# A two-hop graph kernel: twelve instead of sixteen adjacency blocks above the diagonal summed while the matrix streams in

**Profile.** One profiled execution on the slowest core, in us unless ns is written; L12 is line 12 of the kernel. 1 busy time (PEld: TensorE's weight loads), 2 busy tenths in 40 slices (PEclk: granted clock), 3 DMA queues, 4 the chain that ended last, 5 costly groups with the idle time before them and its releaser, 6 DMA issues. The chain is left out here.

```text
span 1089.5 us, 27482 instructions
## 1 busy us (share of the span) xinstructions
PE 948.7 (87%) x11314; PEld 693.5 (64%) x11314; DVE 795.7 (73%) x2094; ACT 568.0 (52%) x620; POOL 109.6 (10%) x136
## 2 busy tenths in 40 slices
PE   3777666777888888989989989998999999999996
PEld 3776666666777766777777777773666544444443
DVE  3887887788698698699778868858354566666664
ACT  3977777877787777857867766720222000000000
POOL 2000031024013004001001000002000000000001
PEclk9998888988998999999999989999999999999998
DMA  9999999999999999989989979900000000000000
GB/s 339 386 390 407 408 408 408 392 409 407 358 400 407 352 399 403 389 322 404 402 314 402 390 299 388 379 36 1 1 1 1 1 11 10 11 10 11 1 11 21
DMA packets 87598, 274.67 MB, mean 252 GB/s; under 512 B 21937, under 2 KB 21937, under 8 KB 87473
## 3 DMA queue, kind: packets, MB, share of 16 engines
q1 hardware_dynamic: 84928, 272.27, 64.7%
q10 hardware_dynamic: 2544, 0.62, 0.3%
HBM read 270.78 MB, written 2.10 MB: 250 GB/s over the span
## 5 line engine op out<-in xcount | busy, mean ns | idle before, releaser
L401 ACT ACTIVATE signs<-raw 128x2048 uint8<-128x2048 uint32 x256 | 488.2, 1908 | 130.0 <-DMA raw<-in_adj 128.6
L640 PE MATMUL accx<-parts,planes 128*128 128x129 f16 x4096 | 283.4, 232 | 76.9 <-DVE planes L917 75.5
L896 DVE TENSOR_SCALAR marks<-raw 128x2048 uint8<-128x2048 f32 x256 | 307.9, 1242 | 38.1 <-DMA raw<-in_adj 29.7
L640 PEld LDWEIGHTS accx<-parts,planes 128*128 128x128 fp8e4 x4096 | 265.5, 104 | 88.6 <-issue 84.7
L1098 DVE TENSOR_SCALAR ring<-packed 128x256 uint32<-128x256 uint32 (+1 forms) x736 | 147.7, 276 | 45.1 <-PE accx L774 28.8
L590 PE MATMUL ps_pack<-pow,marks 128*128 128x32 bf16 x4096 | 123.8, 177 | 32.4 <-DVE marks L896 31.9
L590 PEld LDWEIGHTS ps_pack<-pow,marks 128*128 128x128 fp8e4 x4096 | 118.0, 96 | 46.0 <-issue 39.0
L917 DVE TENSOR_SCALAR planes<-packed 128x256 uint32<-128x256 uint32 x512 | 113.6, 296 | 7.1 <-DVE packed L903 0.5
L664 PE MATMUL accy<-planes,y_pair 128*128 128x512 fp8e4 x448 | 106.7, 381 | 0.0
L774 PE MATMUL accx<-ring,x_pair 128*128 128x512 fp8e4 x448 | 100.0, 379 | 0.0
L774 PE MATMUL accy<-ring,x_pair 128*128 128x512 fp8e4 x384 | 85.0, 379 | 0.0
(11 more groups left out here) (125 smaller groups left out, 808.4 us busy)
## 6 DMA issues: line engine op xcount, KB each, us to landing
raw<-in_adj SPq DMA_DIRECT2D x256, 1024.0 KB, 9.9
out<-result SPq DMA_DIRECT2D x7, 256.0 KB, 2.6
zpart<-in_x SPq DMA_DIRECT2D x6, 256.0 KB, 12.2
zpart<-in_x ACTq DMA_DIRECT2D x2, 256.0 KB, 11.3
out<-result SPq DMA_DIRECT2D x2, 128.0 KB, 2.0
w_own<-in_L_gnn_W ACTq DMA_DIRECT2D x4, 16.0 KB, 9.8
w_own<-in_L_gnn_W SPq DMA_DIRECT2D x4, 16.0 KB, 9.2
bias<-in_L_gnn_b ACTq DMA_DIRECT2D x1, 32.0 KB, 11.1
```

Source lines behind the costliest of these rows:

```text
L401: act.activation(signs[:, piece % 2, :], raw[:, piece % SLOTS, :].bitcast(U32), ACT.Sign, accum_out=nonzero[:, piece:piece + 1]).then_inc( ...
L640: mm = pe.matmul(row_products(tile), planes[:, at, a, q * P:(q + 1) * P], parts[:, I * TB + a, 0:PARTS], start=k == 0 and a == 0 and tile ...
L896: dve.tensor_scalar(out_ap.bitcast(U8), raw[:, piece % SLOTS, :], 1.0, 64.0, ALU.is_equal, ALU.mult).then_inc(marked, 1)
```

**Old kernel.**

| what | value |
| --- | --- |
| time, median of 3 runs | 1091.54 us (1091.42 to 1092.95) |
| the profiled execution: time, span | 1091.38 us, 1089.5 us |
| TensorE busy | 948.7 us (87%) |
| VectorE busy | 795.7 us (73%) |
| ScalarE busy | 568.0 us (52%) |
| read from memory | 270.78 MB |
| GB/s in slices 6 to 8 of 40 | 408, 408, 408 |
| GB/s in slices 20 to 27 of 40 | 402, 314, 402, 390, 299, 388, 379, 36 |
| L774 accx, accy, upper (matmuls with `x2_pair` only) | 379 ns each |
| L701 upper | x256, 60.0 us, 386 ns each |

**Reference program.**

```python
deg = jnp.clip(jnp.sum(adj, axis=1, keepdims=True) + 1.0, 1.0, None)
h_neigh = (adj @ X + X) / deg
z = jnp.concatenate([X, h_neigh], axis=1) @ W + b
out = jax.nn.relu(z)
y = _layernorm(X + out / jnp.maximum(jnp.linalg.norm(out, axis=1, keepdims=True), 1e-12))
x2 = y
for k in range(2):
    agg = adj @ x2
    x2 = jnp.tanh(jnp.concatenate([agg, x2], axis=1) @ W1[k])
result = _layernorm(y + x2)
```

**Patch.** Two upper entries go: `(6, 6, 2, (4, 5))` and `(7, 2, 0, (4, 5))`. Each had two parts (the halves of a row), of two blocks each. So rows 2 and 0 have their blocks (2,4), (2,5), (0,4) and (0,5) in the units after the stream, 8 units more. In `ONE_ROWS` rows 1 and 2 change places. The first three rows in that list, and with them the first 20 units, are those of before.

```diff
 UPPER_ROWS = [(2, 6, 0, (0, 1)), (3, 2, 1, (1,)), (3, 6, 0, (2,)), (4, 2, 1, (2,)), (4, 6, 2, (2, 3)), (5, 2, 0, (3,)),
-              (5, 6, 1, (3, 4)), (6, 2, 3, (3, 4)), (6, 6, 2, (4, 5)), (7, 2, 0, (4, 5))]
+              (5, 6, 1, (3, 4)), (6, 2, 3, (3, 4))]
...
-ONE_ROWS = [4, 5, 3, 1, 0, 2, 6, 7]
+ONE_ROWS = [4, 5, 3, 2, 0, 1, 6, 7]
```

**Forecast.** TensorE was taken to bound the kernel after the stream, with the reads close behind TensorE in the stream. 13.8 us added after it less 13 us back in it gave +0.8 us: 1092.3 us, range 1087.5 to 1096.5.

**Effect.** Slower: a run takes 0.56% more time than it did.

The changed kernel is slower: 1098.95 us (median of 6 runs, 1096.96 to 1100.62) against 1092.28 us for the kernel before in the same job (6 runs, 1091.42 to 1095.63). The ratio is 1.0056, with a 95% interval of 1.0038 to 1.0073, so the change costs about 6.1 us (the two medians lie 6.7 us apart). The forecast was 1092.3 us, 1087.5 to 1096.5; the result lies above it.

What follows compares the result with a forecast made beforehand.

Steps and rivals of the forecast that it cites:

- the 13 us of the forecast: In the stream: taking out the four upper parts and their small products makes the stream end 13 us earlier.
- After the stream, +13.8 us, all on the path: After the stream, where TensorE works almost without a gap: 8 more units at 1.73 us add 13.8 us in full.
- 18.3 us of TensorE removed from the stream: In the stream: four parts of 3.45 us until the next work, each with a product of about 1.1 us, go.
- 6.4 us sooner for the end of the reads: In row 7 the reads are close behind: 3.4 us back at the row's start, only about 3 us in the row.
- 7 us sooner from the end of the reads to the last product: At the stream's end: without TensorE's backlog the 24 us from last read to last product become about 17, 7 back.
- 17 us for the last piece's own way: At the stream's end, without backlog: marks, pack, save, spread and the last pair's products take about 17 us.
- The rival named in the forecast, in which only 9 us come back: In the stream: reads do not speed up as TensorE's granted clock falls; 9 us back, 1096.3 us; slower given 0.34.

**Why the prediction was wrong.**

The measured outcome, 6.1 us slower, has one main cause. After the stream 8 units more cost 13.7 us in full, while in the stream only 7.9 us came back for 18.3 us of TensorE's work taken out, because of the order in which TensorE and VectorE hand over each pair. TensorE packs the second half of the next pair late, and VectorE then saves and spreads its bits in about 2.5 us; in that time TensorE's program holds one product of 1.73 us, or none, and TensorE stands idle for 0.95 us or more. The removed work had been filling these gaps. The numbers that show it: with nine products of 1.11 us put back into the gaps, 10 us of work, the stretch from the last upper part that both kernels have to the first unit summed in `accy`, some 21 us behind the stream's end, took 142.6 us instead of 142.5 us; with the second packing moved ahead of a product so that the gap closes, it took 137.9 us, and the kernel's ratio to the one before fell from 1.0056 to 1.0004. With the four blocks left out of the stream and of the units after it, the kernel took 1084.16 us against 1091.53 us, so the stream's half alone is worth 7.2 us and not the 13 us of the forecast.

Point by point:

- **After the stream, +13.8 us, all on the path: right.** 13.7 us was measured. TensorE runs there without a gap that matters, so work moved there is paid at its full price.
- **18.3 us of TensorE removed from the stream: right as work, and rightly not taken as time.** The small products of 1.11 us brought nothing: in row 7 a pair with one took 9.82 us in the kernel before, and a pair with neither took 9.81 us in the changed one. A pair with an upper part of 3.45 us took 12.47 us before (668.91 to 681.38 us), so taking it out brought about 2.65 us. The other 0.8 us is the gap of 1.1 us that opened, less 0.3 us in which TensorE had stood still for the marks before. At the pair g = 61 four transposes then waited 1.24 us for VectorE besides.
- **6.4 us sooner for the end of the reads (3.4 at the start of row 7 and 3 later): right in size.** In the window from 710 us the kernel before moved 0.23 MB, so its reads ended near 710.6 us; the changed kernel at 293 of 407 GB/s for 10 us ended them near 707.2 us. Counted from the start of the last upper part that both kernels have (605.27 and 607.89 us) that is 105.3 and 99.3 us, 6.0 us sooner. Row 6's last product began 36.8 and 34.1 us behind that mark (642.06 and 642.02 us), so 2.7 us of the forecast 3.4 us came at the row's start, and 3.3 us came later. VectorE's wait of 3.63 us for that product stayed what it was; it lies 2.7 us earlier.
- **7 us sooner from the end of the reads to the last product: the step that failed.** The forecast took it that TensorE would have no backlog once it was lighter, and counted 17 us for the last piece's own way, which no row of it showed. It took 22.1 us (707.2 to 729.29) after 24.0 us before, so 1.9 us came back and not 7. The way itself was sized well: 2.7 us from the last byte to the last marks (703.3 to 705.98 us in the kernel with the packing moved) and 14.5 us from the last pair's second packing to its last product (714.84 to 729.29 us) are 17.2 us. But the changed kernel began that packing 7.6 us after the last byte; about 4.9 us of this are backlog. A pair takes 9.81 us in the handover and 10.3 us to read, so TensorE gains only 0.5 us a pair on the reads, 2 to 3 us in the five or six pairs left, and it still had two pairs to do when the last byte came. Even with the packing moved ahead the last product ended 19.0 us after the last byte (703.3 to 722.3 us). The forecast's terms make 13.4 us for the stream's gain, 7.9 us was measured, and 5.1 of the 5.5 us between them are this step.
- **The rival named in the forecast, in which only 9 us come back: nearest in the time, wrong in the mechanism.** It gave 1096.3 us, 4.8 us slower, where 6.1 us was measured, but by reads that do not speed up and a falling clock. The reads did reach 404 to 407 GB/s in row 7 from 660 us, and halving them in row 7 left the stretch at 143.0 us against 142.5 us. The granted clock fell at the row's start in both kernels (0.83 before and 0.91 changed, from 640 to 660 us), so it explains no loss.

What could have been read in advance: in the kernel before, the timeline shows the product of the pair after one with neither upper part nor small product beginning 0.95 us late, for planes. This is that row, at the end of its stream:

```profile
723.77 1.98 PE L640 MATMUL accx<-parts,planes 128*128 128x129 f16 x32 [0.95 <-DVE planes L917]
```

The pair before it, g = 62, was the only one there with nothing in the slot. By this one line each removal is priced at its length less 0.95 us: four times 2.5 us and four times 0.16 us, 10.6 us back and 3.2 us slower. That is nearer than the forecast, and still more than the 7.9 us that came back. The Trainium skill says in "Perfetto Trace Analysis", section Optimization Strategy, that one looks for the gaps of the engine one optimizes for, finds what each waits for, and makes that start sooner. That is what the moved packing did, and the traces agree: the stretch became 4.6 us shorter. The same section of the Trainium skill says that a gap which repeats can mean too little memory for the next tile. Here no buffer was added, and the gap before each pair went with the order of two groups of instructions alone.

**What to carry to other kernels.**

Here work that was taken out of an engine's stream paid only what exceeded the gap that opened in its place: look behind it for what the engine would wait for next, and do the same pair without it, if one is in the trace. A DMA share of 1.0 does not prove that reads bind a stage; halving their bytes does the test in one run. And before fillers are taken out of a gap, see whether the gap itself can be closed by giving the other engine its input earlier in the program.

**What the runs showed of the hardware.**

The reads held 404 to 407 GB/s from 660 to 700 us, in row 7 of the changed kernel, near the 408 GB/s of its slices 4 to 7 (on the page of the kernel before 408 GB/s stands in slices 5 to 7, where the table of before says 6 to 8). TensorE waited there for VectorE and not for data. With half the bytes the reads ran at 212 GB/s at the same pace of TensorE, 9.81 us a pair.

After some waits the same work of TensorE took up to 1.8 times as long. In the kernel with the second packing ahead the timeline of TensorE shows it behind the wait of 3.62 us at row 7's start, and again behind one of 1.99 us near the row's end:

```profile
643.75 3.27 PE L640 MATMUL accx<-parts,planes 128*128 128x129 f16 x32 [3.62 <-DVE planes L919]
...
696.37 0.63 PE L597 MATMUL ps_epi<-ident,zpart 128*128 128x128 f32 x4 [1.99 <-DVE own L1025]
...
697.63 3.59 PE L640 MATMUL accx<-parts,planes 128*128 128x129 f16 x32
```

The 32 matmuls take 1.98 us elsewhere. The granted clock was 0.50 from 644 to 646 us and from 698 to 700 us, the lower of the two levels of 1.2 and 2.4 GHz. The penalty is some 1.3 to 1.6 us each time. Not every wait brings it: in the changed kernel the product behind the wait of 3.61 us took 1.99 us at a granted clock of 1.00, and the one behind the next wait, of 2.69 us, took 3.44 us at 0.50 (656 to 658 us). In the kernel before it was the product at 647.57 us, with 3.63 us.
